# Attention and mixture-of-experts layer: 21 sorted tiles ahead of eight dense units, and batch six routed ahead of batch seven

**Trace summary.** One profiled execution on the slowest core, in us unless ns is written; L12 is line 12 of the kernel. 1 busy time (PEld: TensorE's weight loads), 2 busy tenths in 40 slices (PEclk: granted clock), 3 DMA queues, 4 the chain that ended last, 5 costly groups with the idle time before them and its releaser, 6 DMA issues.

```text
span 185.4 us, 4599 instructions
## 1 busy us (share of the span) xinstructions
PE 171.8 (93%) x1540; PEld 118.0 (64%) x1540; DVE 118.9 (64%) x419; ACT 87.4 (47%) x187; POOL 98.3 (53%) x136
## 2 busy tenths in 40 slices
PE   7899889899999999999998999999999988999980
PEld 2566665577677677668776666656764446677750
DVE  0394855366698798746766876822978885456541
ACT  2253356675655475475564464674120035535510
POOL 7456461500791598498396094183146004776782
PEclk9999999999999999999999999999999999999997
DMA  4899889999900001001001001001002145676310
GB/s 145 244 366 336 263 286 366 344 342 349 311 33 0 4 0 59 4 0 61 0 4 59 2 4 59 4 21 40 0 0 87 59 116 150 173 195 211 136 32 29
DMA packets 17048, 22.68 MB, mean 122 GB/s; under 512 B 3223, under 2 KB 10879, under 8 KB 17025
## 3 DMA queue, kind: packets, MB, share of 16 engines
q1 hardware_dynamic: 14496, 18.00, 31.1%
q0 software_dynamic: 1680, 3.71, 5.7%
q10 hardware_dynamic: 850, 0.68, 1.3%
HBM read 9.59 MB, written 13.71 MB: 126 GB/s over the span
## 4 chain that ended last, share of the span: by engine, by line
PE 68%; DVE 16%; issue 6%; POOL 4%; ACT 3%; POOLq 1%; DVEq 0%; ACTq 0%
PE bank L1050 8%; PE bank L1090 7%; PE bank L1020 7%; PE s_ps L1000 7%; PE bank L1141 5%; PE bank L981 4%; PE bank L1077 4%; PE s_ps L1149 3%; PE s_ps L1141 3%; DVE x_sb L852 3%; PE bank L1059 3%; PE bank L1118 3%; DVE smax L672 3%; POOL out_dram L451 2%; PE s_ps L1132 2%
## 5 line engine op out<-in xcount | busy, mean ns | idle before, releaser
L565 ACT ACTIVATE probs<-s_ps 77x512 f32<-77x512 f32 x64 | 32.7, 591 | 21.0 <-PE s_ps L1004 21.0
L672 DVE TENSOR_REDUCE smax<-bank 128x4 f32<-128x308 f32 x64 | 26.1, 470 | 15.4 <-PE bank L981 15.4
L451 POOL DMA_INDIRECT out_dram<-ys,xs x21 | 20.7, 986 | 17.8 <-DVE ys L831 13.4
L364 POOL TENSOR_TENSOR rstd<-mv,minus_half 128x2 f32<-128x2 f32 x8 | 5.8, 729 | 41.0 <-DVE xrow L713 41.0
L1000 PE MATMUL s_ps<-qT,kz 32*77 32x256 f32 x256 | 24.5, 389 | 0.6 <-ACT nmaxT L536 0.6
L435 POOL DMA_INDIRECT sorted_x<-xrow,row x14 | 14.4, 1025 | 6.3 <-DVE row L775 3.3
L1020 PE MATMUL bank<-probs,vaug 77*32 77x256 f32 x256 | 17.2, 385 | 0.0
L1050 PE MATMUL bank<-xnT,wq_sb 128*128 128x256 f32 x64 | 15.4, 384 | 1.2 <-DVE smax L672 0.8
L1141 PE MATMUL bank<-we_sb,xsT 128*128 x56 | 15.2, 394 | 1.3 <-DVE xsT L825 0.9
L1090 PE MATMUL bank<-wo_sb,attnT 128*128 128x256 f32 x64 | 15.8, 390 | 0.5 <-DVE smax L672 0.5
L1000 PEld LDWEIGHTS s_ps<-qT,kz 32*77 32x77 f32 x256 | 12.0, 141 | 5.8 <-issue 4.8
(11 more groups left out here) (149 smaller groups left out, 329.7 us busy)
## 6 DMA issues: line engine op xcount, KB each, us to landing
sorted_x<-zeros SPq DMA_DIRECT2D x11, 783.0 KB, 12.4
xs<-sorted_x SPq DMA_DIRECT2D x21, 130.5 KB, 2.3
x_sb<-in_x_dram SPq DMA_DIRECT2D x8, 256.0 KB, 7.7
we_sb<-in_L_ffn_expert_w_dram SPq DMA_DIRECT2D x15, 128.0 KB
we_less<-in_L_ffn_expert_w_dram SPq DMA_DIRECT2D x8, 128.0 KB
ctx_sb<-in_ctx_dram ACTq DMA_DIRECT2D x2, 231.0 KB
out_dram<-ys,xs POOLq DMA_INDIRECT x21, 2.9
wq_sb<-in_L_xattn_Wq_dram SPq DMA_DIRECT2D x1, 256.0 KB, 4.9
```

Of the source, the lines that this page charges most:

```text
L451: g.indirect_dma_start(out_rows[:, :], bass.IndirectOffsetOnAxis(ap=xs[n % RING][:, TOKEN:TOKEN + 1].bitcast(U32), axis=0), ys[n % RING][: ...
L565: a.activation(probs[:, n % U].rearrange("p r s -> p (r s)"), s_ps[r][0:SK, :], ACT.Exp).then_inc(S["exp"], 1)
L672: v.tensor_reduce(smax[:, i, 4 * r:4 * r + 4], bank_of["mx", b, k][:, 0:4 * SK].rearrange("p (h k) -> p h k", k=SK), AX_X, ALU.max).then_i ...
```

**Timings so far.**

| what | before |
|---|---|
| time, median of 3 runs | 187.75 us (187.21 to 188.29) |
| profiled execution, its own time | 187.64 us |
| span of the profiled execution | 185.4 us |
| mean granted TensorE clock | 0.994 of full speed |
| busy share: TensorE / VectorE / ScalarE / GpSimd | 93% / 64% / 47% / 53% |
| first normalisation on GpSimd (with an addition, L358) | 592 ns each, 16 times |
| TensorE's wait for the second normalisation on GpSimd (L376) | 0.5 us in all, once |

**Reference program.**

```python
x = x + xattn(layernorm(x), ctx, Wq, bq, Wk, bk, Wv, bv, Wo, bo)
h = layernorm(x)                                     # 2048 tokens of 256
probs = softmax(h @ router_w + router_b)             # (2048, 8)
gate, idx = max(probs), argmax(probs)
out_all = einsum('th,ehd->ted', h, expert_w) + expert_b
x = x + gate * out_all[token, idx]                   # the chosen expert alone
```

**Modification.** Batch six's `x2T`, `lg`, `wo` and `rank` of batch five are drawn into the last step, ahead of the second half of batch seven's scores, and the rank of batch six stands first in the tail; VectorE instead of ScalarE copies batch six's turned rows. In the tail all 21 tiles follow the sort, batch seven's `x2T` stands behind the fourth and its `lg` behind the sixth tile, and the eight dense units close the list. Apart from that, a row of the sorted table is padded from 261 to 264 floats, and the second normalisation adds a negated mean, which VectorE makes by one more small operation a batch, instead of subtracting the mean.

```diff
     LESS, FROM = P, (0, P + 1)
-    ONE, STD, MEAN, GATE, TOKEN, ROW = DM, DM + 1, DM + 2, DM + 3, DM + 4, DM + 5
+    ONE, STD, MEAN, GATE, TOKEN, ROW = DM, DM + 1, DM + 2, DM + 3, DM + 4, DM + 8
     EVEN = P - P // 8
...
             if step == L:
-                plan = [("pv", k, 1), ("S", L, 0), ("S", L, 1), ("oT", k, 0), ("oT", k, 1), ("S", L, 2), ("S", L, 3),
-                        ("pv", L, 0), ("aT", k, 0), ("pv", L, 1)]
+
+                plan = [("pv", E, 1), ("S", L, 0), ("oT", E, 0), ("oT", E, 1), ("S", L, 1), ("x2T", E - 1, 0),
+                        ("aT", E, 0), ("lg", E - 1, 0), ("wo", E, 0), ("rank", E - 1, 0), ("S", L, 2), ("S", L, 3),
+                        ("pv", L, 0), ("x2T", E, 0), ("lg", E, 0), ("pv", L, 1)]
             elif step == -FRONT:
...
 
-        TAIL = [("x2T", E - 1, 0), ("oT", L, 0), ("oT", L, 1), ("wo", E, 0), ("aT", L, 0), ("lg", E - 1, 0),
-                ("wo", L, 0), ("warm", 4, 0), ("rank", E - 1, 0), ("warm", 8, 0), ("x2T", E, 0), ("warm", 1, 0), ("x2T", L, 0),
-                ("lg", E, 0), ("lg", L, 0), ("warm", 3, 0), ("rank", E, 0), *dense(0, 6), *tiles(0, 11), *dense(6, 7),
-                *tiles(11, ST), *dense(7, U)]
+        TAIL = [("rank", E, 0), ("oT", L, 0), ("oT", L, 1), ("warm", 5, 0), ("aT", L, 0), ("warm", 2, 0), ("wo", L, 0),
+                ("warm", 12, 0), *tiles(0, 4), ("x2T", L, 0), *tiles(4, 6), ("lg", L, 0), *tiles(6, ST), *dense(0, U)]
 
...
 
+
+        def x2T_taken(b):
+
+            return (S["x2T_dve"], 1) if b == E else (S["x2T_sb"], b + 1 - (b > E))
+
         def freed_by(job):
 
             kind, b, k = job
             if kind == "lg":
                 return s_rt[b], 2
+            if kind == "x2T":
+                return x2T_taken(b)
             return {"mx": (S["smax"], T * RG * b + k + 1), "nm": (S["nm_sb"], b + 1), "wo": (S["x2"], b + 1),
-                    "x2T": (S["x2T_sb"], b + 1), "oT": (S["onorm"], T * b + k + 1),
+                    "oT": (S["onorm"], T * b + k + 1),
                     "aT": (S["aT_sb"], b + 1), "xT": (S["xT_sb"], b + 1), "q": (S["q_sb"], C * (b + 1)),
...
                     g.tensor_scalar(xrow[:, k, i, 0:DM], x_sb[:, k, i], mv2[:, k, i, 0:1], rstd2[:, k, i:i + 1],
-                                    ALU.subtract, ALU.mult).then_inc(S["xn2"], 1)
+                                    ALU.add, ALU.mult).then_inc(S["xn2"], 1)
                 deviation(k)
...
                     scatter(b)
-            for kind, n, _ in TAIL:
-                if kind == "wo":
-                    spread2(n)
-                    if n == L:
-                        deviation(E)
-                elif kind == "rank":
-                    scatter(n)
-                elif kind == "tile":
-                    put(n)
+            spread2(E)
+            scatter(E - 1)
+            deviation(E)
+            scatter(E)
+            spread2(L)
+            for n in range(ST):
+                put(n)
 
...
                         exp_logits(b)
+                    elif (kind, b) == ("x2T", E):
+                        continue
                     elif kind in take and (kind, c) != ("keys", 1):
...
                     take_aT(n)
-                elif kind == "lg":
+                elif (kind, n) in (("rank", E), ("lg", L)):
                     exp_logits(n)
...
                 v.tensor_scalar(mv2[:, b, :, 1], mv2[:, b, :, 1], EPS, None, ALU.add)
-                v.tensor_copy(xrow[:, b, :, MEAN], mv2[:, b, :, 0]).then_inc(S["var2"], 1)
+                v.tensor_copy(xrow[:, b, :, MEAN], mv2[:, b, :, 0])
+                v.tensor_scalar(mv2[:, b, :, 0], mv2[:, b, :, 0], -1.0, None, ALU.mult).then_inc(S["var2"], 1)
+
+            def take_x2T(b):
+
+                dve.wait_ge(S["x2T"], b + 1)
+                dve.wait_ge(S["lg_ps"], b - 1)
+                v.tensor_copy(xn2T[:, :, b % 2, :],
+                              bank_of["x2T", b, 0][:].rearrange("p (c s) -> p c s", c=C)).then_inc(S["x2T_dve"], 1)
 
...
                 if step == L:
+                    route(E - 1)
+                    residual(E)
+                    ranked(E - 1)
+                    gates(E - 1)
+                    norm2(E)
+                    rows(E - 1)
+                    take_x2T(E)
                     continue
...
 
-            divide(L)
-            residual(E)
-            route(E - 1)
-            residual(L)
-            norm2(E)
-            norm2(L)
-            ranked(E - 1)
-            gates(E - 1)
-            rows(E - 1)
             route(E)
             ranked(E)
             gates(E)
             rows(E)
+            divide(L)
             tile_list(NG - 1)
-            route(L)
-            gates(L)
-            shares(L)
+            residual(L)
+            norm2(L)
             for kind, n, i in TAIL:
                 if kind == "dense":
                     take_dense(n)
+                elif kind == "lg":
+                    route(L)
+                    gates(L)
+                    shares(L)
                 elif kind == "tile":
...
```

More of the change, by code:

```diff
@@ L183, in xattn_moe_kernel @@
                  "v v_sb bn1 ag1 var1 rstd1 xn1 bvo bo2 xbias mx smax nmh nml nm nm_sb "
-                 "scores exp pv pv_sb oT rec onorm aT aT_sb wo_ps x2 bn2 ag2 var2 rstd2 xn2 x2T x2T_sb "
+                 "scores exp pv pv_sb oT rec onorm aT aT_sb wo_ps x2 bn2 ag2 var2 rstd2 xn2 x2T x2T_sb x2T_dve "
                  "lg_ps oh token one elg sum gate share dense acc out "
@@ L393, in _ @@
                    channel_multiplier=T).then_inc(S["token"], 1)
+            g.memset(xrow[:, :, :, TOKEN + 1:ROW], 0.0).then_inc(S["one"], 1)
             g.memset(xrow[:, :, :, ONE], 1.0).then_inc(S["one"], 1)
@@ L430, in scatter @@
                     pool.wait_ge(S["token"], 1)
-                    pool.wait_ge(S["one"], 1)
+                    pool.wait_ge(S["one"], 2)
                 if b == GROUPS[group_of[b]][0]:
@@ L1095, in job @@
                     if b == 0:
-                        pe.wait_ge(S["one"], 1)
+                        pe.wait_ge(S["one"], 2)
                     for c in range(C):
@@ L1114, in job @@
                         pe.wait_ge(S["wr_b"], 16)
-                    pe.wait_ge(S["x2T_sb"], b + 1)
+                    pe.wait_ge(*x2T_taken(b))
                     for i in range(T):
```

**Effect.** Run time went up by 4.1%.

The changed kernel takes 195.31 us (194.70 to 195.94, 4 runs), against 187.64 us for the kernel before: a ratio of 1.0406, with a 95% interval of 1.0356 to 1.0456. It is slower by 7.7 us. The profiled span is 193.8 us, 8.4 us longer than before (the profiled execution is the slowest of the four).

A forecast was written before the change was run, and what follows sets the result against it. TensorE was taken to bound the tail, ending at 184.6 us; 4.3 us more made a span of 188.9 us, 3.5 us longer. Less 1.2 us for the loop: 2.3 us slower, 190.0 us, range 187.0 to 192.2 us.

The forecast's parts named there:

- the dense units lose their place as cover: Tail: the change takes away the dense units that covered the wait for the sort; no separate size given.
- Eight dense units: End of the tail: eight dense units on TensorE, 1.73 us each, 13.8 us in all.
- The way to a faster kernel that was weighed: Tail: first tile at 140 us, tiles at 1.15 us each, giving 186.3 us; chance of faster 0.18.
- the start of the first tile: Tail, behind batch six's sort: first tile near 142.8 us instead of 150.4 us.
- the loop's gain: Loop ahead of the tail: GpSimd's normalisation falling from 1223 towards 592 ns, granted 1.2 us.
- The rank of batch six: Ahead of the tiles: output projection at 124.0 us, about 9.5 us to the rank, so 133.5 us.
- From the rank to the first load: Between batch six's rank and the tiles: loads begin 6.5 us behind the rank, as before.
- The load's way to TensorE: From the first load to the first tile: 2.8 us allowed.
- the tiles: Tail: 21 tiles at 1.25 us, 26.3 us, plus batch seven's transposes and logits, 1.7 us.
- the ending: Behind TensorE's last unit: the last addition and store need some 4.3 us more.

**Why the prediction had the direction right and the size wrong.**

**The main cause.** While batch six's tokens are sorted, scattered and read back, TensorE can do no sorted tile. Before, six dense units, 10.4 us of work, stood in that wait. The change puts them behind the tiles and brings the first tile only 3.4 us forward (150.36 to 146.92 us), so TensorE ends later. That the cover is what counts is shown by the kernel before with its tail order alone changed, 195.92 us against 187.22 us, and by the same kernel with three units left ahead, 190.07 us: 5.85 us back for 5.2 us of covered work. Batch six's earlier place in the last step cannot pay for it, and takes the cover away by itself: with the old order put back in the changed kernel it took 196.75 us, since batch seven's rows are then ready only at 147.56 us, when the sorted rows have landed as well. Of the 7.7 us, 2.3 us go back to TensorE's lower clock in the last step: with the clock held there by warm-up matmuls the changed kernel took 192.97 us. The Trainium skill's page "Perfetto Trace Analysis", section "Optimization Strategy", says that in kernels whose most-contended engine changes over time, interleaving these regimes may improve performance. These runs agree: 187.22 us with dense units in the wait for the sort, and 195.92 us with all of them behind the tiles.

**Right: in the changed kernel TensorE bounds the tail, and the dense units lose their place as cover.** The forecast was slower, by 2.3 us; measured were 7.7 us, 195.31 us, outside the range of 187.0 to 192.2 us. Eight dense units were priced at 13.8 us and took 13.9 us (176.68 to 190.6 us). Of the kernel before it was said too that TensorE works without a break and bounds the tail. That was not quite so: it waited 0.33 and 0.94 us for copies of the first tiles' rows (at 151.29 and 153.57 us), and from 174.8 us on the chain that ended last ran through GpSimd's puts. The way to a faster kernel that was weighed, a first tile at 140 us and 1.15 us a tile, lay farther off than the forecast: 146.92 us and 1.34 us a tile (28.2 / 21) were measured.

**Wrong: the start of the first tile, forecast at 142.8 us, measured at 146.92 us.** This is the term that failed, 4.1 us of the 6.1 us by which the span was missed (187.7 us forecast with the loop's gain, 193.8 us measured). Two steps inside it were mis-sized:

- The rank of batch six was put at 133.5 us and came at 136.37 us. Of these 2.9 us, 1.1 us lie ahead of batch six's output projection, put at 124.0 us and begun at 125.08 us: TensorE had waited 1.08 us for ScalarE's copy of batch five's turned rows. The other 1.8 us lie between projection and rank, 11.3 us instead of 9.5 us. The forecast let batch six's chain run at the full clock, as before. But with batch seven's work moved out of its gaps, TensorE waits for each link, was busy for only 4.60 of 6.30 us, and then worked at a granted clock of 0.70 and later 0.50 of full speed; batch six's logits took 1.64 us and, behind the rank, eight transposes 1.94 us. With the waits filled by 16 warm-up matmuls the clock stayed at 1.00, the same logits took 1.06 us and the transposes 1.07 us, projection to rank 10.0 us (124.65 to 134.62 us), the first tile came at 144.35 us, and the kernel took 192.97 us. So the clock is worth 2.3 us of the time. At the first tile the two traces differ by 2.57 us, of which 0.38 us come from ahead of the last step and not from the clock. The Trainium skill's page "TensorE: Matmul & The Clock Gate", section "Part 1: The HAM clock gate", says that the throttled 1.2 GHz is the default state and that activity releases it to 2.4 GHz. The trace agrees: 0.50 was granted from 137.2 to 139.2 us, behind the waits, and 1.00 from 141.0 us on, behind warm-up matmuls and transposes.
- From the rank to the first load the forecast took 6.5 us, as before; it took 8.34 us. VectorE's division of batch seven had been moved ahead of the list of tiles, so the list ended at 143.7 us although batch six's row numbers were ready at 138.1 us. Before, the last wait ahead of the loads was for the scatter of the rows; now SyncE, which issues the loads, waited 1.6 us for the list when the scatter had landed. With the clock held, rank to load was still 7.43 us, with 1.0 us of waiting for the list.

The load's way to TensorE gave 0.6 us back, 2.2 us instead of the 2.8 us allowed.

**Wrong, smaller: the tiles.** The forecast gave 28.0 us for 21 tiles with batch seven's transposes and logits among them; they took 29.8 us (146.92 to 176.68 us), the tiles alone 28.2 us. Their price of 1.25 us had been read where the loads ran 4.0 us ahead of the first tile (146.39 and 150.36 us), 26.3 us in all. With the tiles started right behind the loads they took 28.4 us when the order alone was changed and 28.2 us with three units left ahead, both without batch seven's work among them, and 27.6 us in the changed kernel with the clock held. With the old order put back in the changed kernel, where the loads ran 15.8 us ahead, they took 25.3 us. So the longer tiles go with a start right behind the loads. TensorE's own waits for loaded rows behind the start of the first tile are only 0.9 us in the changed kernel (0.61 and 0.31 us); how the rest comes about is not shown.

**Wrong, smaller: the gain in the loop.** 1.2 us were granted for GpSimd's faster normalisation. It did fall from 1223 to 553 ns, but the last step begins at 117.88 us, before at 117.62 us: TensorE had waited for it only once, 0.5 us, and nearly all of its work was off the path. No run tried this part of the change alone.

**Wrong in the other direction: the ending.** From TensorE's end 4.3 us were allowed; from VectorE's last addition, which starts where TensorE ends, to the end of the span it took 3.2 us. Before, the last put, from 181.28 to 182.3 us, had set the end at 185.4 us; now the puts are over at 179.3 us.

What is left open: of the 5.75 us by which the changed kernel with the clock held stays above the kernel before, the part of the division ahead of the list was not tried by itself. SyncE's wait bounds it: the loads waited 1.0 us for the list there, so with the division behind the list they could start at most 1.0 us earlier before the scatter holds them. Moving it alone would delay batch seven's residual, which VectorE does ahead of the tiles.

**What to carry to other kernels.**

Work that depends on nothing is worth most in the wait that nothing else can fill: before moving it to the end, compare how much earlier the waiting work can start with the whole length of what is moved. To bring a chain of dependent steps forward by taking other work out of its gaps bought less here than the gaps promised, as TensorE waited for each link and fell to its lower clock. A forecast for such a chain has to price its matmuls at both levels of the clock, and to count what stands ahead of it on every engine, not on TensorE alone. The price of a job read where its loads run well ahead need not hold where it starts right behind them: a tile took 1.25 us in the one case and 1.34 us in the other.

**What the hardware showed beside.**

GpSimd's normalisation over 128x256 floats took 1223 ns with a subtraction and rows 261 floats apart, and 553 ns with an addition and rows 264 floats apart. The change made both at once and no run separates them. The first normalisation, which added already and whose rows stand 256 floats apart, took 592 ns before and 588 ns after, on the mean. VectorE normalises batches six and seven by the same operations on the same rows, and there the change made no difference: one instruction took 408 ns before and 410 ns after (medians of four).
